# Counting every fourth slot after its square, and moving a cut and a scaling to DVE, in a graph layer with an exact top-350 guard

## What was changed

ScalarE counts both chunks of every fourth slot from the squared values, ahead of the tanh of the odd chunk and without waiting for its transposition. It does so in two pieces for each chunk and writes the signs to a scratch tile. DVE takes the maximum of chunks 3 and 5 in place of GpSimd. DVE scales the finished rows in four instructions (subtract the mean, multiply by the inverse deviation); of the normalisation GpSimd keeps only the power. The guard's fields `cnt` and `need` move into another tile.

```diff
+FIRST_CUTS = (3, 5)
...
-    BY_ACT = 2 * (COUNTS - fold_index[COUNTS])
-    PER_TWO = 2 * by_fold[:2 * WIDES].count(False)
+    BY_ACT = 4 * (COUNTS - fold_index[COUNTS])
+    PER_TWO = 4 * by_fold[:2 * WIDES].count(False)
...
             elif done <= COUNTS:
-                engine.wait_ge(s_counted, 2 * (done - fold_index[done]))
+                engine.wait_ge(s_counted, 4 * (done - fold_index[done]))
...
+            def scale(g):
+
+                dve.wait_ge(norm_step, g + 1)
+                if g >= 1:
+                    dve.wait_ge(o_stored, 16 * g)
+                scale_tiles(slice(0, TILES))
+
+            def scale_tiles(tiles):
+
+                for t in range(tiles.start, tiles.stop):
+                    ins = V.tensor_scalar(o_sb[:, t * D:(t + 1) * D], y_sb[:, t * D:(t + 1) * D], mean[:, t:t + 1],
+                                          rstd[:, t:t + 1], ALU.subtract, ALU.mult)
+                ins.then_inc(o_ready, 1)
...
+                if k + 1 in FIRST_CUTS:
+                    a = a_chunk(k + 1)
+                    V.tensor_scalar(a, a, 0.0, None, ALU.max).then_inc(cut_first, 1)
+                if c == SCALE_AT and g >= 2:
+                    scale(g - 2)
...
             def square(k):
-                act.wait_ge(cut_ready, squares_of_kind(k))
+                if k in FIRST_CUTS:
+                    act.wait_ge(cut_first, FIRST_CUTS.index(k) + 1)
+                else:
+                    act.wait_ge(cut_ready, squares_of_kind(k) - len(FIRST_CUTS))
...
-            def count_turned(k):
-
-                at = 2 * (k // 2 - fold_index[k // 2]) + k % 2
-                act.wait_ge(turned, k + 1)
-                S.activation(a_chunk(k), a_chunk(k), ACT.Sign, accum_out=s_count[:, at:at + 1]).then_inc(s_counted, 1)
+            def count_squared(k):
+
+                wait_squared(act, k)
+                for part, strips in enumerate((slice(0, FEW), slice(FEW, STRIPS))):
+                    at = 4 * (k // 2 - fold_index[k // 2]) + 2 * (k % 2) + part
+                    if at >= 1:
+                        act.wait_ge(s_counted, at)
+                    S.activation(junk[:, 0:strips.stop - strips.start, :], a_chunk(k)[:, strips, :], ACT.Sign,
+                                 accum_out=s_count[:, at:at + 1]).then_inc(s_counted, 1)
...
-                    if k == LAST + 1 and not by_fold[COUNTS - 1]:
-                        count_turned(LAST - 1)
                     filter(k - 1)
                 elif k % 2 == 1 and k >= 3:
                     if k > 3:
                         filter(k - 2)
-                    if not by_fold[k // 2 - 1]:
-                        count_turned(k - 2)
                     square(k)
                     filter(k - 1)
                     if not by_fold[k // 2]:
-                        count_turned(k - 1)
+                        count_squared(k - 1)
+                        count_squared(k)
...
-            def normalise(g):
...
+            def power(g):
+
+                pool.wait_ge(mv_ready, g + 1)
                 if g >= 1:
                     pool.wait_ge(o_ready, g)
-                    pool.wait_ge(o_stored, 16 * g)
-                pool.wait_ge(mv_ready, g + 1)
-                G.tensor_tensor(o, y, mean[:, :].unsqueeze(2).broadcast_to([D, TILES, D]), ALU.subtract)\
-                    .then_inc(norm_step, 1)
                 G.tensor_tensor(rstd[:, :], var_eps[:, :], minus_half[:, :], ALU.pow).then_inc(norm_step, 1)
-                pool.wait_ge(norm_step, 2 * g + 2)
-                G.tensor_tensor(o, o, rstd[:, :].unsqueeze(2).broadcast_to([D, TILES, D]), ALU.mult).then_inc(o_ready, 1)
...
-                    if not on_vector[2 * n - 3]:
+                    if not on_vector[2 * n - 3] and 2 * n - 3 not in FIRST_CUTS:
                         cut(2 * n - 3)
                     wait_slot(pool, n)
...
                 if w == 1 and g >= 2:
-                    normalise(g - 2)
+                    power(g - 2)
             cut(ALL - 1)
-            normalise(GROUPS - 2)
+            power(GROUPS - 2)
```

More of the change, by code:

```diff
@@ L49, in build @@
     RELU_AT, TURN_AT, FINISH_AT = CHUNKS // 4 + 1, CHUNKS // 2, 3 * CHUNKS // 4
+    SCALE_AT = CHUNKS // 4
     X_STEPS = N // GROUP
@@ L134, in build @@
         cut_ready = sem("cut_ready")
+        cut_first = sem("cut_first")
         squared_v = sem("squared_v")
@@ L217, in build @@
         EXACT_STEPS = 2 + 6 * STEP_BITS + 11
-        search_i = sb("search_i", [D, 4], I32)
+        search_i = sb("search_i", [D, 6], I32)
         thr_i, cand_i, bit_i, ok_i = (search_i[:, n:n + 1] for n in range(4))
-        kept_count = sb("kept_count", [D, 2])
-        cnt, need = kept_count[:, 0:1], kept_count[:, 1:2]
+        cnt, need = (search_i[:, n:n + 1].bitcast(F32) for n in (4, 5))
         def exact_rows(dve, V, moments):
@@ L397, in _ @@
             finish(GROUPS - 2)
+            scale(GROUPS - 2)
             STEPS = (TILES + 4) * (GROUPS - 1)
@@ L411, in scale_half @@
             def scale_half(half):
[L412 to L416, removed]
+                dve.wait_ge(norm_step, GROUPS + half)
+                scale_tiles(slice(2 * half, 2 * half + 2))
             dve.wait_ge(x_loaded, 16 * GROUPS)
@@ L475, in count_last_group @@
                         act.wait_ge(a_counted, 2 * c + part)
+                    else:
+                        act.wait_ge(s_counted, BY_ACT)
                     S.activation(junk[:, 0:strips.stop - strips.start, :], a_chunk(k)[:, strips, :], ACT.Sign,
                                  accum_out=a_count[:, c, part:part + 1]).then_inc(a_counted, 1)
-            def count_turned(k):
-                at = 2 * (k // 2 - fold_index[k // 2]) + k % 2
-                act.wait_ge(turned, k + 1)
-                S.activation(a_chunk(k), a_chunk(k), ACT.Sign, accum_out=s_count[:, at:at + 1]).then_inc(s_counted, 1)
+            def count_squared(k):
[6 more added lines that the diff above has]
+                                 accum_out=s_count[:, at:at + 1]).then_inc(s_counted, 1)
             def count_folded(n):
@@ L714, in _ @@
             pe.wait_ge(f_counted, 4 + fold_index[COUNTS])
-            pe.wait_ge(s_counted, 2 * (COUNTS - fold_index[COUNTS]))
+            pe.wait_ge(s_counted, BY_ACT)
             pe.wait_ge(a_counted, 2 * CHUNKS)
@@ L755, in _ @@
             pool.wait_ge(half_set, 1)
-            def normalise(g):
-                y = y_sb[:, :].rearrange("p (t d) -> p t d", t=TILES)
-                o = o_sb[:, :].rearrange("p (t d) -> p t d", t=TILES)
+            def power(g):
+                pool.wait_ge(mv_ready, g + 1)
                 if g >= 1:
                     pool.wait_ge(o_ready, g)
-                    pool.wait_ge(o_stored, 16 * g)
-                pool.wait_ge(mv_ready, g + 1)
-                G.tensor_tensor(o, y, mean[:, :].unsqueeze(2).broadcast_to([D, TILES, D]), ALU.subtract)\
-                    .then_inc(norm_step, 1)
                 G.tensor_tensor(rstd[:, :], var_eps[:, :], minus_half[:, :], ALU.pow).then_inc(norm_step, 1)
-                pool.wait_ge(norm_step, 2 * g + 2)
-                G.tensor_tensor(o, o, rstd[:, :].unsqueeze(2).broadcast_to([D, TILES, D]), ALU.mult).then_inc(o_ready, 1)
             def cut(k):
```

## The computation

```python
sim = jnp.tanh(adj * simlar)                    # simlar is adj
filt = sim * (adj > 0).astype(sim.dtype)
vals, idx = jax.lax.top_k(filt, 350)
nnz = jnp.sum(filt != 0, axis=1)
keep = jnp.arange(350)[None, :] < nnz[:, None]
new_adj = jnp.zeros_like(filt).at[rows, idx].set(jnp.where(keep, vals, 0.0))
h2 = jnp.tanh(h @ W_proj + b_proj)
feat = jax.nn.relu(new_adj @ (h2 @ W_gcn) + b_gcn)
x = _layernorm(x + feat, axis=-1)               # h is x
```

## The kernel as it stood

| What | Value |
| --- | --- |
| median of 3 runs | 1051.21 us (1049.22 to 1052.67) |
| the profiled execution, its own time | 1049.51 us |
| the profiled execution, span of the trace | 1047.7 us |
| busy PE, DVE, ACT, POOL | 989.8, 889.5, 876.9, 881.4 us (94%, 85%, 84%, 84%) |
| chain that ended last | PE 55%, DVE 21%, issue 12%, POOL 6%, ACT 3%, DMA 2% |
| moved from HBM | 277.17 MB read, 269 GB/s over the span |

### Its profile

How to read it: one execution, slowest core, us unless ns; L and a number is a source line. 1 busy time by engine, 2 the same in 40 slices (tenths; PEclk the granted TensorE clock), 3 DMA queues, 4 the chain that set the end, 5 groups by cost and what they waited for, 6 DMA issues and landing times.

```text
span 1047.7 us, 8930 instructions
## 1 busy us (share of the span) xinstructions
PE 989.8 (94%) x3203; PEld 465.0 (44%) x3203; DVE 889.5 (85%) x413; ACT 876.9 (84%) x437; POOL 881.4 (84%) x1137
## 2 busy tenths in 40 slices
PE   9997999999999899999999899999999999999697
PEld 6643344434434343443434344343434434344486
DVE  0889797998979799897979989797998979899684
ACT  6778798797879879797987979788797988879894
POOL 6496997979799797989979798997979889794811
PEclk9999899999999999999999999999999999999999
DMA  9976996979799697988979698896969889795811
GB/s 316 342 258 227 314 323 226 323 236 321 247 305 314 226 323 234 321 268 296 313 230 320 221 334 275 281 319 228 321 227 326 287 270 320 231 322 184 281 44 33
DMA packets 167726, 282.55 MB, mean 270 GB/s; under 512 B 83072, under 2 KB 100096, under 8 KB 167680
## 3 DMA queue, kind: packets, MB, share of 16 engines
q0 software_dynamic: 147456, 269.03, 76.8%
q1 hardware_dynamic: 19648, 12.73, 4.1%
q10 hardware_dynamic: 576, 0.20, 0.1%
HBM read 277.17 MB, written 4.19 MB: 269 GB/s over the span
## 4 chain that ended last, share of the span: by engine, by line
PE 55%; DVE 21%; issue 12%; POOL 6%; ACT 3%; DMA 2%; SPq 0%; POOLq 0%; DVEq 0%
PE acc L652 48%; DVE t_tiles L371 11%; DVE a_tiles L364 8%; POOL a_tiles L784 4%; PE work L637 3%; DMA a_tiles<-in_adj 2%; PE acc L676 2%; PE work L676 2%; POOL a_tiles L774 1%; ACT t_tiles L494 1%; ACT junk L476 1%; ACT a_tiles L467 1%; DVE stats L344 1%; DMA g_sb<-in_x 1%; DVE y_sb L339 0%
## 5 line engine op out<-in xcount | busy, mean ns | idle before, releaser
L652 PE MATMUL acc<-t_tiles,g_sb 128*128 128x512 f32 x1920 | 838.4, 596 | 4.2 <-ACT t_tiles L494 4.2
L784 POOL DMA_DIRECT2D a_tiles<-in_adj x1024 | 607.9, 602 | 102.2 <-ACT a_tiles L483 93.7
L371 DVE STREAM_TRANSPOSE t_tiles<-a_tiles 128x4096 f32<-128x4096 f32 x128 | 561.4, 4422 | 34.9 <-ACT a_tiles L467 34.8
L652 PEld LDWEIGHTS acc<-t_tiles,g_sb 128*128 128x128 f32 x1920 | 361.5, 190 | 463.5 <-issue 456.9
L494 ACT ACTIVATE t_tiles<-t_tiles 128x4096 f32<-128x4096 f32 x128 | 462.5, 3613 | 113.6 <-DVE t_tiles L371 113.6
L364 DVE SCALAR_TENSOR_TENSOR a_tiles<-a_tiles 128x4096 f32<-128x4096 f32 x67 | 295.2, 4406 | 107.5 <-DMA a_tiles<-in_adj 107.3
L774 POOL TENSOR_SCALAR a_tiles<-a_tiles 128x4096 f32<-128x4096 f32 x61 | 220.4, 3613 | 32.8 <-DVE a_tiles L364 31.7
L467 ACT ACTIVATE a_tiles<-a_tiles 128x4096 f32<-128x4096 f32 x61 | 220.0, 3606 | 30.4 <-POOL a_tiles L774 30.3
L483 ACT ACTIVATE a_tiles<-a_tiles 128x4096 f32<-128x4096 f32 x30 | 108.1, 3604 | 0.0
L637 PE MATMUL work<-a_tiles,fold_bf 128*32 128x512 bf16 x720 | 49.9, 396 | 35.2 <-issue 35.2
L637 PEld LDWEIGHTS work<-a_tiles,fold_bf 128*32 128x32 bf16 x720 | 15.7, 95 | 72.4 <-issue 61.3
(11 more groups left out here) (74 smaller groups left out, 196.6 us busy)
## 6 DMA issues: line engine op xcount, KB each, us to landing
a_tiles<-in_adj POOLq DMA_DIRECT2D x1024, 256.0 KB, 5.5
x_sb<-in_x SPq DMA_DIRECT2D x16, 256.0 KB, 8.3
out_dram<-o_sb SPq DMA_DIRECT2D x15, 256.0 KB, 4.8
g_sb<-in_x SPq DMA_DIRECT2D x3, 1024.0 KB, 10.6
g_sb<-in_x SPq DMA_DIRECT2D x4, 256.0 KB, 3.9
out_dram<-o_sb SPq DMA_DIRECT2D x2, 128.0 KB, 2.0
eye_sb<-in_eye ACTq DMA_DIRECT2D x1, 64.0 KB, 3.4
junk<-in_L_gnn_W_proj ACTq DMA_DIRECT2D x1, 64.0 KB, 3.8
```

Of the source, the lines that this page charges most:

```text
L371: V.transpose(t_tiles[:, k % T_RING, :].rearrange("p (b i r) -> p i b r", i=STRIPS, r=32), a_chunk(k).rearrange("p i (b r) -> p i b r", r= ...
L652: ins = T.matmul(acc[:, g % 2, :], g_sb[:, c, b, :], t_tiles[:, k % T_RING, b * GROUP:(b + 1) * GROUP], start=(c == 0 and b == 0), stop=(c ...
L784: pool.dma_start(dst, src).then_inc(a_loaded[n % A_RING], 16)
```

## Forecast, written ahead of the run

TensorE was taken to bound the steady groups, with a hole left by loads waiting for ScalarE's count. Credits of 20 us (13 groups), 2 us (start) and 1 us (end) took 1051.2 less 23 to 1028 us, between 1019 and 1042.

## Measured

Run time went down by 3.4%.

The changed kernel takes 1014.37 us (median of 4 runs, 1013.92 to 1015.84) against 1050.22 us for the kernel before beside it: a ratio of 0.9661, 95% interval 0.9635 to 0.9688. The profiled execution took 1014.52 us, with a span of 1012.7 us against 1047.7 us: 35.0 us less.

A forecast was written before the change was run, and what follows sets the result against it.

The forecast's parts named there:

- The mechanism, that the load of a slot waits for ScalarE's count: Steady groups: GpSimd's load waits for ScalarE's count of fourth slots; counting earlier frees the slot about 4 us earlier.
- The wait of 6.2 us: GpSimd ahead of its load issues: 93.7 us of waiting for ScalarE's count, 15 times, 6.2 us each.
- a group of 61.33 us: Steady groups of the kernel before: five groups took 61.33 us each, 2.3 us over TensorE's floor of 59.01.
- Two thirds of 2.3 us over 13 groups, 20 us: Steady groups: TensorE loses 2.3 us a group to a hole; two thirds of that credited over 13 groups, 20 us.
- the next limits: Steady groups: DVE and ScalarE limit next; the odd chunk's tanh waits behind both counts, DVE for a ScalarE square.
- 1 us at the end: Last group: one count leaves ScalarE's queue, credited with 1 us.
- 2 us net at the start: Start: GpSimd issues the fourth slot's load without first cutting a chunk, DVE takes two passes; 2 us net gain.
- GpSimd's lost work, counted as part of the gain: Each group: GpSimd loses a 1.58 us subtraction and the multiplication, so gains more than the 2.3 us TensorE loses.
- The prediction's strongest way to a slower kernel, a new hole of 0.5 us in every group: Every group: delayed tanh and DVE's extra work make a hole about 0.5 us over the old; near 1058 us; slower 0.07.
- the 1 us that was allowed for them: DVE in each group: four small scalings added, estimated at under 1 us.

## Review

### Why the prediction was wrong in size and right in its mechanism

The prediction was 1028 us, between 1019 and 1042; the kernel takes 1014.37 us. The main cause of the gain is the earlier count of the odd chunk of every fourth slot: the kernel before with the new count alone takes 1011.75 us (ratio 0.9612), and the changed kernel with only that count moved back behind its tanh takes 1063.29 us (ratio 1.0103).

In the terms of the prediction's sum, 20 us were credited to 13 of the like groups, 1 us to the last group and 2 us to the start, 23 in all. By the traces they gave 28.35, 7.61 and -0.96 us, 35.0 in all.

**The mechanism, that the load of a slot waits for ScalarE's count: right.** The prediction had the slot free about 4 us earlier; the traces show 3.9 us (12.36 against 8.47 us from the first count to the load issue), and the wait for the count fell from 93.7 to 34.1 us over the run. The size is partly luck: the prediction's words take away a count and a tanh, about 7 us by its own figures. Only the tanh left the stretch, 3.5 us of ScalarE's order, with 1.2 us of waiting and another small count; the four pieces took back 0.9. Two of its readings are a little off as well. The wait of 6.2 us is an average over one first wait of 8.52, one last wait of 16.08 and thirteen of 5.3 us. And a group of 61.33 us takes its start from the chain of waits and its end from the timeline; by the timeline alone it is 61.37.

**"Two thirds of 2.3 us over 13 groups, 20 us": too small, and the step that failed.** All of it came back. The mean group went from 61.21 to 59.02 us, the floor of 59.01 us that the prediction had read from one group of the kernel before; 13 times 2.18 is 28.35 us. A third had been held back because DVE and ScalarE would be the next limits and the odd chunk's tanh now stands behind both counts. No row shows such a limit: TensorE is busy through every window of the steady groups while DVE is at 91% and ScalarE at 87% of the span, and its main matmuls wait 7.2 us for a tanh in the whole run, all of it before 140 us. The tanh is later, but it lands in a ring of four chunks ahead of TensorE, and that ring fills: DVE waits 27.5 us in all, 20 times, for a place in it. Busy shares near the limit are no price by themselves; the lateness of the tanh had to be set against the lead in the ring.

**"1 us at the end": too small, 7.61 us.** The prediction priced the one count that leaves ScalarE's queue in the last group. It missed that a load hung behind that count. In the kernel before, GpSimd stood 16.08 us ahead of the last group's third slot (start us, us, instruction, idle before):

```profile
970.98 9.52 POOL L784 DMA_DIRECT2D a_tiles<-in_adj  x16 [16.08 <-ACT a_tiles L483]
```

The end came 76.7 us after this load, and 76.9 to 77.0 us after it in three other kernels where it also left late. In the changed kernel, counted from the last turn-back but one, the load leaves 18.4 us earlier and no longer holds the end. About 3.2 of the 7.6 us come from that one count: with it put back alone, the load left 13.7 us later and the end was 3.2 us longer by the trace. The other 4.4 us go the same way, because the groups before run without holes and ScalarE comes to the slot sooner. The split rests on one trace each.

**"2 us net at the start": wrong in sign, and small.** The first turn-back, TensorE's transposing of the first group's rows, came 0.96 us later, at 140.46 us. With GpSimd cutting chunks 3 and 5 as before and the new count it came at 139.52 us, as before. With DVE's two cuts and the old count it came at 136.59 us: by that trace the cuts give what was credited to them, but not beside the new count, and why not stays open.

**GpSimd's lost work, counted as part of the gain: wrong.** The kernel before was paced by GpSimd in every group from the second on: 64 load issues of 0.594 us, four cuts of 3.61 us and 3.65 us of normalisation make 56.1 us, and with the 5.3 us wait for the count that is the 61.4 us from one such stalled load to the next. It reads as if less work on GpSimd would help. But by the order of the program the wait is the end of a loop through the loads, the squares, the transpositions and the tanh, so work taken off GpSimd came back as wait: with the cuts and the scaling on DVE and the old count, GpSimd's wait for the count rose from 93.7 to 121.6 us and the kernel took 1061.08 us against 1052.87. Why that is 8 us slower, and not equal, stays open.

**The prediction's strongest way to a slower kernel, a new hole of 0.5 us in every group: did not come.** It was tied to the later tanh and to DVE's extra work. DVE's four scalings took 1.11 us in most groups, a little over the 1 us that was allowed for them, and the groups are at the floor all the same.

The Trainium skill, Perfetto Trace Analysis, section Optimization Strategy, says to find the gaps on the engine that one is optimising and what blocks it there. The traces agree: the gaps were TensorE's, and the wait that ended last on the way back from them was the count's, while the busy shares of the others (DVE 85%, ScalarE 84%, GpSimd 84%) did not tell them apart.

### What to carry to other kernels

A buffer comes free with its last reader, and a reader that nobody waits for otherwise can stand anywhere in an engine's order: put it ahead of work that has a ring of lead. A wait that closes a loop is shortened by what stands before its end on the releasing engine; taking work from the waiting engine here only lengthened the wait. Look for the same release in the last part of the kernel, where one late load is not hidden by the groups behind it.

### What the runs showed of the hardware

DVE's scaling is not free of GpSimd. Four scalings took 1.11 to 1.15 us in most groups, but in the changed kernel's last group 4.44 us, over one cut on GpSimd (timeline of DVE and GpSimd, one row each):

```profile
936.46 4.44 DVE L389 TENSOR_SCALAR o_sb<-y_sb,mean,rstd 128x128 f32<-128x128 f32 x4
...
936.70 3.60 POOL L793 TENSOR_SCALAR a_tiles<-a_tiles 128x4096 f32<-128x4096 f32 x1 [1.97 <-DVE a_tiles L366]
```

In the chain of waits the first two scalings end at 937.13 us and the other two start at 940.30 us, when the cut ends:

```profile
936.54 0.59 DVE o_sb L389 x2
937.13 3.17 issue
940.30 0.59 DVE o_sb L389 x2
940.89 4.37 DVE t_tiles L373
```

It goes the other way too. GpSimd's power took 1.03 us alone. In the kernel with the old count and the moves to DVE it began under a DVE square in fourteen groups and took 1.35 to 1.88 us; whenever it had begun, it ended 0.9 us after the square, as here, where the square ends at 526.00 us:

```profile
521.58 4.42 DVE L366 SCALAR_TENSOR_TENSOR a_tiles<-a_tiles 128x4096 f32<-128x4096 f32 x1
...
525.54 1.35 POOL L784 TENSOR_TENSOR rstd<-var_eps,minus_half 128x4 f32<-128x4 f32 x1
```

The Trainium skill, SBUF — State Buffer, section Who interferes with whom, says that GpSimd shares a pair of ports with DVE: of a DVE instruction in a two-port mode and GpSimd, whoever issues first holds the pair for its whole instruction, and a DVE instruction with two SBUF inputs contends with a GpSimd instruction that reads SBUF. The scalings that went on when the cut ended and the power that ended behind the square agree; that the scaling ran in a two-port mode is shown by no row. One case goes further than either: in another group of the changed kernel the four scalings took 6.19 us from 342.55 us, and the cut that they outlasted began only at 344.52 us, after load issues; what held them until then stays open. Transpositions took 4.40 to 4.45 us each, beside cuts and load issues too.

DVE took the maximum of a 128x4096 f32 chunk in 2.28 and 2.38 us, where GpSimd's cut takes 3.61 us and DVE's square, with two inputs, 4.4 us. The Trainium skill, VectorE: DVE Perf Modes, section The perf-mode tier table, gives `tensor_scalar` on f32 in SBUF twice the rate of `tensor_tensor`; 2.3 us with one input against 4.4 with two agrees.
